# A second buffer for the copied sums, and another order of VectorE's work, in a four-layer conditioned convolution

### Which function is being tuned?

```python
# x: (128, 128, 2048) f32: samples, channels, positions; c: (128, 128) f32
def conv_layer(x, c, weight, c_weight, bias):      # layers 0 and 2
    out = lax.conv_general_dilated(x, weight, window_strides=(1,), padding=[(4, 4)],
                                   dimension_numbers=('NCH', 'OIH', 'NCH'), feature_group_count=4)
    return out + einsum('nd,od->no', c, c_weight)[:, :, None] + bias[None, :, None]

def mix_layer(x, c, W0, b0, W1, b1, W2, b2, weight, bias_k):    # layers 1 and 3
    h = gelu(c @ W0 + b0); h = gelu(h @ W1 + b1)
    att = softmax(h @ W2 + b2)                     # 8 experts
    agg_w = einsum('bk,koi->boi', att, weight[..., 0])
    return einsum('boi,bih->boh', agg_w, x) + (att @ bias_k)[:, :, None]

x = x + conv_layer(x, ...)   # L0, kernel width 9, 4 groups
x = x + mix_layer(x, ...)    # L1, a matrix of its own for each sample
x = x + conv_layer(x, ...)   # L2
x = x + mix_layer(x, ...)    # L3
```

### What does the change do?

`shared` becomes two buffers, one for each convolution, and ScalarE waits before it writes one only for the additions that last read that buffer. VectorE's `step` takes another order: all four differences of `x2` come first (ONLY_EVEN and ONLY_ODD each wait for the product of the first convolution that reads its place), then the additions of the first convolution, then all four differences of the next `xin` (BOTH waits for the outer product of the second convolution that reads its place, SIGNED for the other), and the additions of the second convolution last.

```diff
-        shared = sb("shared", [P, 2, GROUPS, BANK])
+        shared = [sb(f"shared{v}", [P, 2, GROUPS, BANK]) for v in range(2)]
...
-            def take_sums(v, n, earlier):
-
-                if earlier is not None:
-                    act.wait_ge(y_ready[1 - v], 2 * earlier + 2)
+            def take_sums(v, n):
                 for j, half in enumerate((A, B_HALF)):
                     act.wait_ge(conv_done[v], PRODUCTS * n + 1 + j)
-                    nc.scalar.copy(shared[:, j], psum[:, half, :, :]).then_inc(shared_ready[v], 1)
+                    if not (whole(n) and n == 0):
+                        act.wait_ge(y_ready[v], 2 * n)
+                    nc.scalar.copy(shared[v][:, j], psum[:, half, :, :]).then_inc(shared_ready[v], 1)
...
             def outputs(v, n):
                 flat = y[v][:].rearrange("p j g b m -> p j (g b m)")
-                kept = shared[:].rearrange("p j g c -> p j (g c)")
+                kept = shared[v][:].rearrange("p j g c -> p j (g c)")
...
             def step(i):
                 if has_middle(i):
+                    diff_of_x2(i - 1, (BOTH, SIGNED))
                     if has_front(i):
-                        diff_of_x2(i - 1, (BOTH, SIGNED))
-                    else:
-                        diff_of_x2(i - 1, (BOTH, SIGNED, ONLY_EVEN, ONLY_ODD))
+                        dve.wait_ge(conv_done[0], PRODUCTS * i + 1)
+                    diff_of_x2(i - 1, (ONLY_EVEN,))
+                    if has_front(i):
+                        dve.wait_ge(conv_done[0], PRODUCTS * i + 2)
+                    diff_of_x2(i - 1, (ONLY_ODD,))
                 if has_front(i):
                     outputs(0, i)
                 if whole(i) and i <= 1:
                     stage_agg(i)
-                if has_middle(i) and has_front(i):
-                    dve.wait_ge(conv_done[0], PRODUCTS * i + 2)
-                    diff_of_x2(i - 1, (ONLY_EVEN, ONLY_ODD))
                 if has_next(i):
                     dve.wait_ge(conv_done[0], PRODUCTS * i + 4)
                     diff_of_xin(i + 1, (ONLY_EVEN, ONLY_ODD))
+                    if has_middle(i):
+                        dve.wait_ge(conv_done[1], PRODUCTS * i - 1)
+                    diff_of_xin(i + 1, (BOTH,))
+                    if has_middle(i):
+                        dve.wait_ge(conv_done[1], PRODUCTS * i)
+                    diff_of_xin(i + 1, (SIGNED,))
                 if has_middle(i):
                     outputs(1, i - 1)
-                if has_next(i):
-                    if has_middle(i):
-                        dve.wait_ge(conv_done[1], PRODUCTS * i)
-                    diff_of_xin(i + 1, (BOTH, SIGNED))
```

More of the change, by code:

```diff
@@ L74, in conditioned_layers @@
         scaled = [early[:, 2 + m].rearrange("p (k b) -> p k b", k=EXPERTS) for m in range(2)]
-        taps = [x2[:, 0:3 * BANK], shared[:].rearrange("p n g c -> p (n g c)")[:, 0:3 * BANK]]
+        taps = [x2[:, 0:3 * BANK], shared[1][:].rearrange("p n g c -> p (n g c)")[:, 0:3 * BANK]]
         taps = [t.rearrange("p (d s c) -> p d s c", d=3, s=PH) for t in taps]
@@ L489, in step @@
                         act.wait_ge(taps_ready, 2)
-                    take_sums(0, i, None if whole(i) and i < 2 else i - 2)
+                    take_sums(0, i)
                 if whole(i) and i <= 1:
@@ L506, in step @@
                             act.wait_ge(agg_stored[j], 16 * SETS)
-                    take_sums(1, i - 1, i if has_front(i) else None)
+                    take_sums(1, i - 1)
                 if has_front(i):
```

### What does the profiler show before the change?

One profiled execution on the slowest core, in us unless ns is written; L12 is line 12 of the kernel. 1 busy time (PEld: TensorE's weight loads), 2 busy tenths in 40 slices (PEclk: granted clock), 3 DMA queues, 4 the chain that ended last, 5 costly groups with the idle time before them and its releaser, 6 DMA issues.

```text
span 2768.2 us, 57051 instructions
## 1 busy us (share of the span) xinstructions
PE 2622.8 (95%) x24812; PEld 1174.4 (42%) x24812; DVE 2150.6 (78%) x815; ACT 1492.8 (54%) x852; POOL 36.7 (1%) x31
## 2 busy tenths in 40 slices
PE   6699999999999999999999999999999999999998
PEld 3244444444444444444444444444444444444443
DVE  4578788788788787787887887887887887878873
ACT  2345555555555555555555555555555555555554
POOL 5000000000000000000000000000000000000000
PEclk8699999999999999999999999999999999999999
DMA  5634434334334334334334334334434444443433
GB/s 155 212 131 142 122 114 146 119 114 150 115 114 152 114 114 152 114 114 152 114 115 150 114 121 144 121 121 136 129 121 129 132 126 122 139 123 117 144 92 107
DMA packets 185494, 357.06 MB, mean 129 GB/s; under 512 B 12715, under 2 KB 143795, under 8 KB 152635
## 3 DMA queue, kind: packets, MB, share of 16 engines
q1 hardware_dynamic: 184576, 352.37, 40.6%
q10 hardware_dynamic: 898, 4.39, 0.6%
HBM read 205.72 MB, written 150.99 MB: 129 GB/s over the span
## 4 chain that ended last, share of the span: by engine, by line
PE 66%; DVE 23%; issue 5%; ACT 5%; DMA 2%; DVEq 0%; ACTq 0%; SPq 0%
PE psum L313 25%; PE psum L325 22%; PE psum L350 17%; DVE diff L546 17%; DVE y L602 5%; ACT y L475 4%; DMA mix_dram<-y 1%; DVEq L137 0%; DVE y L595 0%; ACT y L464 0%; DMA select_sb<-select 0%; PE psum L274 0%; PE psum L303 0%; DMA mixw<-mix_dram 0%; ACT x L515 0%
## 5 line engine op out<-in xcount | busy, mean ns | idle before, releaser
L313 PE MATMUL psum<-diff,prod_w 32*128 32x512 f32 x8192 | 932.1, 596 | 89.0 <-DVE diff L546 69.6
L546 DVE TENSOR_TENSOR diff<-xin 128x2052 f32<-128x2052 f32 x256 | 984.4, 3890 | 0.0
L350 PE MATMUL psum<-y,mixw 32*128 32x512 f32 x8192 | 917.2, 595 | 20.2 <-DMA mixw<-mix_dram 13.7
L325 PE MATMUL psum<-diff,prod_w 32*128 32x512 f32 (+1 forms) x8192 | 773.2, 600 | 0.0
L472 ACT COPY shared<-psum 128x2048 f32<-128x2048 f32 x256 | 477.8, 1866 | 493.8 <-PE psum L313 493.8
L602 DVE TENSOR_TENSOR y<-y,shared 128x2048 f32<-128x2048 f32 x128 | 293.4, 2292 | 542.5 <-ACT y L475 542.5
L313 PEld LDWEIGHTS psum<-diff,prod_w 32*128 32x128 f32 x8192 | 414.9, 185 | 594.6 <-issue 410.6
L350 PEld LDWEIGHTS psum<-y,mixw 32*128 32x128 f32 x8192 | 418.5, 186 | 503.3 <-issue 497.6
L475 ACT COPY y<-psum 128x2048 f32<-128x2048 f32 x256 | 477.8, 1867 | 273.0 <-PE psum L325 273.0
L546 DVE TENSOR_TENSOR diff<-x 128x2055 f32<-128x2055 f32 x256 | 576.5, 2295 | 9.6 <-ACT x L515 9.6
L325 PEld LDWEIGHTS psum<-diff,prod_w 32*128 32x128 f32 (+1 forms) x8192 | 314.4, 158 | 435.8 <-issue 419.2
(11 more groups left out here) (57 smaller groups left out, 91.7 us busy)
## 6 DMA issues: line engine op xcount, KB each, us to landing
xin<-x SPq DMA_DIRECT2D x128, 1024.0 KB, 6.6
out<-outb SPq DMA_DIRECT2D x128, 1024.0 KB, 4.7
mixw<-mix_dram SPq DMA_DIRECT2D x512, 128.0 KB, 5.2
mix_dram<-y SPq DMA_DIRECT2D x16, 1024.0 KB, 4.5
y<-experts ACTq DMA_DIRECT2D x2, 512.0 KB, 12.6
x<-conv_w ACTq DMA_DIRECT2D x1, 768.0 KB, 9.6
shared<-conv_w ACTq DMA_DIRECT2D x1, 768.0 KB, 11.0
diff<-expert_rows ACTq DMA_DIRECT2D x4, 144.0 KB
```

Of the source, the lines that this page charges most:

```text
L313: mm = pe.matmul(psum[:, half, g, :], prod_w[v][at, kind, s, :], diff[at, s, :, 0:R], start=first and s == 0, stop=last and s == PH - 1, s ...
L325: return pe.matmul(psum[cols, half, g, :], prod_w[v][at, kind, s, cols], diff[at, s, :, 0:R], start=False, stop=stop, skip_group_check=True)
L350: mm = pe.matmul(psum[:, half, r, :], mixw[m][at, b, g, :], y[m][at, :, g, b, :], start=g == 0, stop=g == GROUPS - 1)
L546: nc.vector.tensor_tensor(into(kind), in0, in1, op).then_inc(diff_ready[v], 1)
```

### How long did it take before?

| | before |
|---|---|
| time, median of 3 runs | 2769.24 us (2769.07 to 2769.81) |
| the profiled execution's own time | 2770.05 us |
| its span in the profile | 2768.2 us |
| mean granted TensorE clock | 0.984 |
| TensorE matmuls busy | 2622.8 us (95%) |
| VectorE busy | 2150.6 us (78%) |
| ScalarE busy | 1492.8 us (54%) |
| DMA engines | 129 GB/s over the span |

### Did it help?

The changed kernel took 2658.76 us (median of 4 runs, 2658.37 to 2659.2), the kernel before 2769.52 us beside it (4 runs, 2769.07 to 2770.21): a ratio of 0.96, with a 95% interval of 0.9583 to 0.9617. The profiled execution has a span of 2656.6 us, against 2768.2, at the same mean granted clock of 0.984.

The account below looks back on a forecast made before the run. The prediction took TensorE as the bound, with one stop a period waiting for VectorE's differences of xin. 60 x 1.86 = 112 us off 2769.2 gives 2657 us, range 2650 to 2675.

Parts of the forecast that it names:

- TensorE is the bound and has one stop a period, on the differences of xin: Steady steps: TensorE bounds; its one stop, ahead of the first convolution, waits for VectorE's xin differences; period 41.26 us.
- The stop costs the difference between the two halves of a period, 21.56 - 19.70 = 1.86 us: TensorE, first mix and first convolution: 1.86 us lost, 1.15 us ahead of BOTH, the rest ahead of SIGNED, partly hidden.
- It comes 60 times: TensorE's stop ahead of the first convolution was counted 60 times, so 60 x 1.86 = 112 us.
- BOTH can start as soon as the outer product on half A is through, some 2 us before the first mix, and both differences are ready before they are asked for: VectorE, xin differences: BOTH starts at about 1437.5, ready about 1441.3, SIGNED about 1445.2, before TensorE asks for either.
- The displaced work finds room: VectorE: additions move to about 1450, x2 differences to about 1450 to 1459, holding nothing; 78% busy leaves room in 39.4 us.
- The second buffer only makes the order possible: Buffers for the sums: the second one was claimed only to make VectorE's new order possible; no time of its own given.
- The clock could have fallen to 0.93 without the regular rest, held to be unlikely: TensorE's granted clock falls from 0.984 to about 0.93, giving about 2811 us; chance of slower overall 0.02.

### Why was the prediction right, and where it was not?

The main cause: in the kernel before, VectorE did the second convolution's additions (two of 2.29 us) ahead of the differences BOTH and SIGNED of the next xin, though TensorE wanted the differences first. BOTH began at 1443.84 us of the trace and SIGNED ended at 1451.51, and TensorE, through with its mix at about 1446.6, stood still until 1447.77. Moving these two differences ahead of the additions, with BOTH waiting only for the product that reads its place, and nothing else, took the kernel from 2769.68 to 2661.28 us, ratio 0.9607 (0.9591 to 0.9623); the whole change has 0.96 (0.9583 to 0.9617), and the intervals overlap. How much of this the move would bring without the earlier start of BOTH was not tried; by an estimate from that run's own timeline, with the old wait SIGNED would be ready at about 1431.9 us and TensorE would want it at about 1434.4, so the stop should be gone even then, given a second buffer. The other two parts of the change, the second buffer for the sums and the earlier x2 differences, gained nothing without the move: the buffers alone took 2770.56 us (ratio 1.0006, 0.9996 to 1.0015), the buffers and the earlier x2 differences together 2771.44 us (1.0009, 1.0 to 1.0019).

- **TensorE is the bound and has one stop a period, on the differences of xin.** Right. The wait on VectorE's differences went from 69.6 us (60 times) to none, and the period from 41.26 to 39.47 us.
- **The stop costs the difference between the two halves of a period, 21.56 - 19.70 = 1.86 us.** Slightly too much. Without the stop the halves are not equal: the first mix with the first convolution still takes 19.77 us, 0.07 more than the other. The stop was worth 21.56 - 19.77 = 1.79 us. The prediction had allowed that a little of the gap might stay.
- **It comes 60 times.** A little too few. The list of waits names VectorE for 60 of them; two more, in the last steps, stand in the timeline of the kernel before as "issue" and are gone after the change:

```profile
2644.78 7.55 PE L313 MATMUL psum<-diff,prod_w 32*128 32x512 f32 x64 [1.20 <-issue]
...
2685.95 7.55 PE L313 MATMUL psum<-diff,prod_w 32*128 32x512 f32 x64 [1.28 <-issue]
```

  62 stops of 1.79 us are 111 us, and the spans differ by 2768.2 - 2656.6 = 111.6 us. The forecast of 60 x 1.86 = 112 us came out so close partly by luck, since one term was too large and the other too small: 60 x 1.79 would be 107 us. The time was 2658.76 us against a forecast of 2657.
- **BOTH can start as soon as the outer product on half A is through, some 2 us before the first mix, and both differences are ready before they are asked for.** Right: it started 2.02 us before the mix, and the pair was done 1.28 us before TensorE began the convolution.
- **The displaced work finds room.** Right: the additions end 10.06 us after the first mix starts, and the last mix that reads them starts 19.77 us after it. The x2 differences end 0.66 us before the first convolution's totals are there. VectorE still idles 5.72 us a period ahead of BOTH, at 81% busy.
- **The second buffer only makes the order possible.** Wrong. With one buffer and the new order the kernel took 2660.15 us (ratio 0.9606, 0.959 to 0.9622). The additions that read the one buffer end 0.55 us before ScalarE's next copy into it starts, and that copy is set off by TensorE's product. The prediction had a time for the end of the additions in the new order, but did not put it beside the start of the next copy.
- **The clock could have fallen to 0.93 without the regular rest, held to be unlikely.** It did not fall, and the 0.93 had been assumed, from no row. The granted clock was 0.984 in both profiles, and it was 1.00 from 200 to 2500 us in both, the upper of the two levels, with TensorE stopping once a period before and not at all after.

The page Perfetto Trace Analysis of the Trainium skill, section Optimization Strategy, advises to find the gaps on the engine that should be saturated, see which instruction ends them, and make that dependency start sooner. The runs agree: the 1.16 us gap named the differences of xin, and starting them sooner gave the 4%. The same section says that a gap that repeats "can mean there isn't enough SBUF/PSUM for the next tile to be allocated". Here it repeated 60 times and did not mean that: another buffer by itself left 69.7 us of the wait, and the order of one engine's queue was the cause.

### What carries over to other kernels?

An engine that is 78% busy can hold up the one that is 95% busy, through the order of its queue alone: list, for each piece of its work, when its inputs are ready and when its reader wants it, and put first what is wanted first. Here the additions had some 10 us to spare and the differences none. Before adding a buffer to allow an order, put the end of the last reader beside the start of the next writer in the trace; here about half a microsecond of room (0.55 us) was enough, and the buffer's 16 KB in each partition (2 x 4 x 512 numbers of 4 bytes) could have been saved. That room is thin. By an estimate from the timeline it is there only because BOTH starts before the last outer product is through; otherwise the additions would end some 1.7 us after the copy now starts. So the second buffer may be worth its place in a kernel whose additions come later; here it gained nothing that could be measured.

### What did the runs show that was not expected?

- A gap can hide in the busy time of a pipelined group. The profile named 69.6 us of waiting, but removing the stop gave 111.6 us of span: 1.16 us of each 1.79 us stood as idle time, and most of the rest was in the first convolution's products, 7.51 us with the wait for SIGNED inside them and 7.06 without. The total of the waits was 63% of what they cost (69.6 of 111); comparing the starts of like pieces of work gave nearly all of it.
- Two halves of a period with the same number of products differ by 0.07 us with no wait in them (19.70 and 19.77 us). In the timeline it lies between the first convolution's outer products and the last mix, 5.95 us from start to start against 5.86 in the other half. In the unrolled steps at the end of the changed kernel, where no loop turns, both take about 19.6 us. The turn of the loop itself stands elsewhere, between the first mix and the next first convolution, and there the time from start to start is 6.94 us, not more than the 6.96 at the same place of the other half. What costs the 0.07 us was not tried.
